# Biases carried by TensorE, expert weights applied after the product, and reordered waits in an eight-stage fp32 transformer kernel

### Which function is being tuned?

```python
# block 2, 8 experts, each token's gate found from integer ids (products: "experts0")
h = relu(einsum('edi,bsi->bsed', proj_in, x));  o = einsum('eid,bsed->bsei', proj_out, h)
out = einsum('bsei,bse->bsi', o, gate)
# block 3: attention with scaled scores, then a mixture where each token takes ONE of 8 experts ("slots")
x = ln(src + attn, n1_g, n1_b)
wts = softmax(top_2(x @ moe_gate_w + moe_gate_b));  chosen = max(top_2 indices)
def expert(W1, B1, G, Bt, W2, B2, rsc):
    hh = gelu(ln(x @ W1 + B1, G, Bt))
    return (hh @ W2 + B2) * rsc + x
moe = expert[chosen](x) * sum(wts)
out = ln(x + moe, n2_g, n2_b)          # then layernorm(input + out)
# blocks 4 and 5: rotary and cross attention
# block 6: ("experts1") 8 routed experts of width 128, six of eight weighted by their softmax score, and a shared one of width 256
y = sum_e(topk_w[e] * (silu(x @ w_gate[e]) * (x @ w_up[e])) @ w_down[e])
y = y + (silu(x @ ws_gate) * (x @ ws_up)) @ ws_down
```

### What was edited?

- Experts0: the first products of a group of tokens wait for that group's low parts, not for all four groups'.
- Slots: both biases enter PSUM by a product of a 2-row matrix of ones with the bias's high and low parts. These parts are made once, by POOL, at the start of the second attention, and stored to a DRAM tensor; a tile loads its two rows of them where it loaded the biases broadcast to 128 rows. The normalised hidden tile is written by ACT. DVE joins operations in pairs, takes the factor of `x1` from POOL, and has a new order of work; POOL too.
- Experts1: the expert's weight is multiplied in by DVE after the out product, into `yg` in SBUF, four operations a unit; the spreading transposes, their copies and the second product of the hidden values go. Gate and up banks are doubled, tokens' high parts are copied from PSUM directly, the router's chain and the layer norm are cut up among the units, and the loops over groups are unrolled.

Where many lines went (VectorE's part of slots, experts1), only the new ones are shown; the old ones stand above.

```diff
+bias_parts = dram("bias_parts_dram", [E, 2, HID + D])
...
+        pool.memset(pair[:].bitcast(F32), 1.0).then_inc(init, 1)
...
+            pool.dma_start(bias[:], t["b12"]).then_inc(bias_loaded, 16)
+            pool.wait_ge(bias_loaded, 16)
+            pool.tensor_copy(biash[:], bias[:]).then_inc(bias_split, 1)
+            pool.wait_ge(bias_split, 1)
+            pool.tensor_tensor(biasl[:], bias[:], biash[:].bitcast(F32), ALU.subtract).then_inc(bias_split, 1)
+            pool.wait_ge(bias_split, 2)
+            for i, part in enumerate((biash, biasl)):
+                pool.dma_start(bias_parts[:, i, :], part[:].bitcast(F32)).then_inc(bias_stored, 16)
...
+                pe.wait_ge(e_xTl, KT * (g + 1))
...
-            pe.wait_ge(e_xTl, KT * NGR)
...
-                wait(sp, t_end, n * 6 - 21)
+                wait(sp, t_end, n * 5 - 18)
                 sp.dma_start(rowt[i][:], routed[bass.ds(n * P, P), :]).then_inc(t_loaded[i], 16)
-                sp.dma_start(b1t[i][:], t["b1"][bass.ds(e, 1)].rearrange("a n -> (a n)").partition_broadcast(P)).then_inc(t_loaded[i], 16)
-                sp.dma_start(b2t[i][:], t["b2"][bass.ds(e, 1)].rearrange("a n -> (a n)").partition_broadcast(P)).then_inc(t_loaded[i], 16)
+                sp.dma_start(biast[i][:].bitcast(F32), bias_parts[bass.ds(e, 1)].rearrange("a p n -> (a p) n")).then_inc(t_loaded[i], 16)
                 sp.dma_start(part[i][:], t["par"][bass.ds(e, 1)].rearrange("a p n -> (a p) n")).then_inc(t_loaded[i], 16)
...
-                    pool.wait_ge(t_h, n * 4 + 4)
-                    wait(pool, t_hn, n)
-                    pool.tensor_tensor(rs1[:], var1[:], minus_half[:, 0:1], ALU.pow).then_inc(t_rs1, 1)
                 if c:
                     n, i, turn = c
-                    pool.wait_ge(t_loaded[i], turn * 64 + 64)
-                    wait(pool, t_end, n * 6 - 3)
+                    x1r, wsum = rowt[i][:, 0:D], rowt[i][:, 2 * D:2 * D + 1]
+                    pool.wait_ge(t_loaded[i], turn * 48 + 48)
+                    pool.wait_ge(t_y, n * 6 + (Y_C - 3))
+                    pool.sem_inc(passed, 1)
+                    pool.tensor_scalar(w1[:], wsum, 1.0, None, ALU.add).then_inc(t_w1, 1)
+                    pool.wait_ge(t_w1, n + 1)
+                    pool.sem_inc(passed, 1)
+                    pool.tensor_scalar(xw[:], x1r, w1[:], None, ALU.mult).then_inc(t_xb, 1)
+                    wait(pool, t_end, n * 5 - 3)
                     pool.tensor_tensor(xpb[:], rowt[i][:, D:2 * D], n2b[:], ALU.add).then_inc(t_xb, 1)
                 if d:
                     n, i, turn = d
-                    pool.wait_ge(t_end, n * 6 + 6)
+                    pool.wait_ge(t_end, n * 5 + 5)
                     wait(pool, t_z, n)
                     pool.tensor_tensor(rs3[:], var3[:], minus_half[:, 0:1], ALU.pow).then_inc(t_rs3, 1)
-                    pool.wait_ge(t_y, n * 7 + (Y_C + 7))
-                    pool.tensor_tensor(rs2[:], var2[:], minus_half[:, 0:1], ALU.pow).then_inc(t_rs2, 1)
+                if a:
+                    n, i, turn = a
+                    pool.wait_ge(t_h, n * 3 + 3)
+                    wait(pool, t_hn, n)
+                    pool.tensor_tensor(rs1[:], var1[:], minus_half[:, 0:1], ALU.pow).then_inc(t_rs1, 1)
                 if d:
                     n, i, turn = d
...
                     pool.indirect_dma_start(out=x3_rows[:, :], out_offset=bass.IndirectOffsetOnAxis(
                         ap=token[i][:, 0:1], axis=0), in_=z[i % 2][:], in_offset=None,
                         bounds_check=TOK - 1, oob_is_err=False).then_inc(t_sent[i], 16)
+                if c:
+                    n, i, turn = c
+                    pool.wait_ge(t_y, n * 6 + (Y_C + 6))
+                    pool.tensor_tensor(rs2[:], var2[:], minus_half[:, 0:1], ALU.pow).then_inc(t_rs2, 1)
...
+                    wait(pe, t_hn, n - 1)
+                    pe.matmul(HB[i % 2][:], pair[:], biast[i][:, 0:HID], start=True, stop=False)
                     pe.wait_ge(t_xT_kept, n + 1)
-                    wait(pe, t_h, n * 4 - 7)
                     for k in range(KT):
                         ins = pe.matmul(HB[i % 2][:], xTt[:, k, :], wa[:, k, bass.ds(e, 1), :].rearrange("p a n -> p (a n)"),
-                                        start=k == 0, stop=k == KT - 1)
+                                        start=False, stop=k == KT - 1)
...
+                    pe.wait_ge(t_y, n * 6 + (Y_C - 9))
+                    pe.matmul(OB[i % 2][:, 0:D], pair[:], biast[i][:, HID:HID + D], start=True, stop=False)
                     for k in range(HC):
                         pe.wait_ge(t_gelu, n * HC + (k + 1))
                         ins = pe.matmul(OB[i % 2][:, 0:D], hT[:, k, :], wb[:, bass.ds(e, 1), k, :].rearrange("p a n -> p (a n)"),
-                                        start=k == 0, stop=k == HC - 1)
+                                        start=False, stop=k == HC - 1)
...
+                if a:
+                    n, i, turn = a
+                    act.wait_ge(t_shift, n + 1)
+                    wait(act, t_hT_made, n - 1)
+                    act.activation(hn[i % 2][:], HB[i % 2][:], ACT.Identity, scale=rs1[:], bias=shift1[:]).then_inc(t_hn, 1)
...
+                if d:
+                    n, m, turn = d
+                    end = chain(t_end, n * 5)
+                    dve.wait_ge(t_rs2, n + 1)
+                    end(lambda: dve.scalar_tensor_tensor(ng[:], res[:], mv2[:, 0:1], n2g[:], ALU.subtract, ALU.mult))
+                    dve.wait_ge(t_xb, n * 2 + 2)
+                    end(lambda: dve.scalar_tensor_tensor(w3[:], ng[:], rs2[:], xpb[:], ALU.mult, ALU.add))
+                    end(lambda: dve.bn_stats(st3[:], w3[:]))
+                    end(lambda: aggregate(mv3, st3))
+                    end(lambda: dve.tensor_scalar(var3[:], mv3[:, 1:2], EPS, None, ALU.add))
                 if a:
                     n, i, turn = a
...
+                    first = chain(t_h, n * 3)
                     dve.wait_ge(t_h_made, n + 1)
+                    first(lambda: dve.bn_stats(st[:], HB[i % 2][:]))
+                    first(lambda: aggregate(mvt, st))
+                    first(lambda: dve.tensor_scalar(var1[:], mvt[:, 1:2], EPS, None, ALU.add))
+                if c:
+                    n, i, turn = c
+                    dve.tensor_copy(token[i][:], rowt[i][:].bitcast(U32)[:, 2 * D + 1:2 * D + 2]).then_inc(t_y, 1)
+                    dve.tensor_tensor(rw[:], rowt[i][:, 2 * D:2 * D + 1], part[i][:, 2 * HC:2 * HC + 1], ALU.mult).then_inc(t_y, 1)
+                    middle = chain(t_y, n * 6, Y_C + 2)
+                if d:
+                    n, m, turn = d
+                    dve.wait_ge(t_rs3, n + 1)
+                    wait(dve, t_sent[(m - 2) % 4], (turn + (1 if m >= 2 else 0)) * 16)
+                    dve.tensor_scalar(z[m % 2][:], w3[:], mv3[:, 0:1], rs3[:], ALU.subtract, ALU.mult).then_inc(t_z, 1)
+                if a:
+                    n, i, turn = a
+                    dve.wait_ge(t_rs1, n + 1)
                     wait(dve, t_hn, n)
...
+                    dve.scalar_tensor_tensor(shift1[:], mvt[:, 0:1], -1.0, rs1[:], ALU.mult, ALU.mult).then_inc(t_shift, 1)
                 if c:
                     n, i, turn = c
...
                     dve.wait_ge(t_o_made, n + 1)
...
+                    dve.wait_ge(t_xb, n * 2 + 1)
+                    dve.wait_ge(t_y, n * 6 + (Y_C + 2))
+                    middle(lambda: dve.scalar_tensor_tensor(res[:], OB[i % 2][:, 0:D], rw[:], xw[:], ALU.mult, ALU.add))
                     middle(lambda: dve.bn_stats(st2[:], res[:]))
...
                     middle(lambda: aggregate(mv2, st2))
                     middle(lambda: dve.tensor_scalar(var2[:], mv2[:, 1:2], EPS, None, ALU.add))
...
+    def gate_up(k):
+        return bank[4 + 2 * (k % 2)], bank[5 + 2 * (k % 2)]
+    def out_bank(k, b):
+        pair = 1 if k < SHARED else k % 2
+        return bank[2 * pair + b // 2][:, (b % 2) * D:(b % 2 + 1) * D]
+    def accumulated(g, k):
+        return g * ACCS + k
...
+            def in_products(g, k):
+                n = g * UNITS + k
+                def product(o, high, low):
                     for i in range(KT):
                         pe.matmul(o[:], high[:, i, k, :], xTh[:, i, :], start=i == 0, stop=False)
                         pe.matmul(o[:], high[:, i, k, :], xTl[:, i, :], start=False, stop=False)
                         ins = pe.matmul(o[:], low[:, i, k, :], xTh[:, i, :], start=False, stop=i == KT - 1)
                     return ins
+                if k == 0:
+                    pe.wait_ge(f_xTl, g * KT + KT)
+                    pe.wait_ge(f_xT_kept, g * KT + KT)
+                if g == 0:
+                    pe.wait_ge(f_wlo, 3 * k + 3)
+                wait(pe, f_silu, n - 1)
+                product(gate_up(k)[0], w7gh, w7gl).then_inc(f_gate_made, 1)
+                wait(pe, f_hid, n - 1)
```

(171 more changed lines are left out.)

219 lines of the change are left out of this document (51 added, 168 removed).

### What did one profiled run look like?

One profiled execution on the slowest core, in us unless ns is written; L12 is line 12 of the kernel. 1 busy time (PEld: TensorE's weight loads), 2 busy tenths in 40 slices (PEclk: granted clock), 3 DMA queues, 4 the chain that ended last, 5 costly groups with the idle time before them and its releaser, 6 DMA issues. The chain is left out here.

```text
span 1747.0 us, 32560 instructions
## 1 busy us (share of the span) xinstructions
PE 1506.0 (86%) x9820; PEld 1138.4 (65%) x9843; DVE 1211.4 (69%) x2540; ACT 784.3 (45%) x2075; POOL 400.1 (23%) x474
## 2 busy tenths in 40 slices
PE   6999979999999789999607665899978999699997
PEld 4666669999888656666504443466646766487776
DVE  4888854545554668888128997699977999545554
ACT  4676622222222167777102221576756777333332
POOL 1222131111110123223033554121212222440000
PEclk9999979999999989999658997899998999799999
DMA  4200020000000180000333331000003000000000
GB/s 170 85 24 18 19 100 25 25 16 32 12 24 0 48 347 19 24 18 13 106 136 91 112 114 43 16 23 21 24 16 121 27 27 26 25 13 24 24 0 25
DMA packets 58954, 88.73 MB, mean 51 GB/s; under 512 B 9662, under 2 KB 45375, under 8 KB 58112
## 3 DMA queue, kind: packets, MB, share of 16 engines
q1 hardware_dynamic: 55008, 75.41, 13.3%
q0 software_dynamic: 3872, 12.41, 1.9%
HBM read 62.81 MB, written 25.90 MB: 51 GB/s over the span
## 5 line engine op out<-in xcount | busy, mean ns | idle before, releaser
L545 ACT ACTIVATE probs<-bank,negmax 128x128 f32<-128x128 f32 x1024 | 288.3, 385 | 81.0 <-DVE negmax L703 74.6
L743 POOL TENSOR_TENSOR qlow<-qk,qhigh 128x512 fp32r<-128x512 f32 x64 | 84.8, 1325 | 539.6 <-ACT qhigh L589 539.6
L929 ACT ACTIVATE hid_high<-bank 128x512 fp32r<-128x512 f32 x128 | 76.5, 598 | 277.5 <-PE bank L882 277.5
L959 DVE SCALAR_TENSOR_TENSOR hid_low<-bank,hid_high 128x512 fp32r<-128x512 f32 x128 | 87.7, 689 | 141.7 <-ACT hid_high L929 139.1
L703 DVE TENSOR_REDUCE negmax<-bank 128x4 f32<-128x512 f32 x256 | 171.9, 686 | 18.4 <-PE bank L519 17.0
L699 DVE COPY probsT<-bank 128x512 f32<-128x512 f32 x256 | 169.5, 685 | 14.5 <-PE bank L419 12.7
L419 PE MATMUL bank<-ident,probs 128*128 128x128 f32 x1024 | 150.3, 280 | 0.0
L896 PE MATMUL bank<-wb_high,hid_high 128*128 128x256 f32 x512 | 144.3, 282 | 0.0
L898 PE MATMUL bank<-wb_high,hid_low 128*128 128x256 f32 x512 | 144.2, 282 | 0.0
L897 PE MATMUL bank<-wb_low,hid_high 128*128 128x256 f32 x512 | 144.1, 281 | 0.0
L518 PE MATMUL bank<-kdiag,qhT 128*128 128x512 f32 x256 | 132.2, 517 | 2.5 <-ACT probs L545 2.2
(11 more groups left out here) (261 smaller groups left out, 3466.5 us busy)
## 6 DMA issues: line engine op xcount, KB each, us to landing
x_dram<-xo SPq DMA_DIRECT2D x48, 128.0 KB, 1.7
x<-x_dram SPq DMA_DIRECT2D x48, 128.0 KB, 2.0
routed_dram<-fill POOLq DMA_DIRECT2D x1, 5934.0 KB, 28.9
t_row<-routed_dram SPq DMA_DIRECT2D x23, 258.0 KB, 2.7
t_b<-in_b SPq DMA_DIRECT2D x23, 256.0 KB, 3.2
w_raw<-in_wa SPq DMA_DIRECT2D x8, 512.0 KB, 3.3
w_raw<-in_wb SPq DMA_DIRECT2D x8, 512.0 KB, 3.2
wa<-in_wa SPq DMA_DIRECT2D x1, 4096.0 KB, 18.9
```

The costliest lines, as they stand in the source:

```text
L545: ins = act.activation(probs[g][:, r, :], SB[g % 2][:, r * P:(r + 1) * P], ACT.Exp, bias=negmax[:, g, r:r + 1])
```

### How fast was the old version?

| what | value |
|---|---|
| median of 3 runs (range) | 1763.41 us (1760.72 to 1768.72) |
| the profiled execution, its span | 1748.83 us, 1747.0 us |
| busy share PE, DVE, ACT, POOL | 86%, 69%, 45%, 23% |
| slots, window 940 to 1100 us | PE busy 104.20, DVE 134.12, POOL 77.77 us of 160, granted clock 0.89 |
| experts1, window 1649 to 1702 us (one group) | PE busy 48.97, DVE 30.04, ACT 20.45 us of 53, clock 1.00 |
| experts1, window 1530 to 1547 us | PE busy 14.87, POOL 17.00 us of 17, clock 0.90 |
| write of `fill` to `routed_dram`, 5934 KB | 28.9 us from issue to landing |
| write of `w3` in successive steps of slots, start | 1001.35, 1008.12, 1015.14 us |
| `rstdg` of successive groups of experts1, start | 1592.06, 1645.77, 1699.11 us |

### What did the forecast say?

The prediction took slots to be bound by DVE and a load loop nearly tying, then PE, and experts1 by PE with DVE nearly tying. Its terms, 22 + 24 + 1 - 18 = 29 us, gave 1734 us, range 1710 to 1752.

### What happened to the run time?

New time over old: 0.9767, so faster.

| | kernel before | changed kernel |
|---|---|---|
| median (range) | 1764.15 us (1760.72 to 1768.72), 4 runs | 1723.31 us (1720.49 to 1726.29), 4 runs |
| ratio to before, 95% interval | | 0.9767 (0.9736 to 0.9798) |
| profiled execution, its span | 1748.83 us, 1747.0 us | 1720.96 us, 1719.1 us |

The medians lie 40.8 us apart, the two profiled executions 27.9 us. Why these two differ had to be explained too. By the stage starts in the two traces the 27.9 us split up as follows.

The account below looks back on a forecast made before the run.

Parts of the forecast that it names:

- 22 us from slots: Slots: a shorter DVE chain, lighter loads and a shorter chain behind the product save about 1 us in each of 23 tiles.
- 24 from experts1: Experts1: without the spreading transposes PE has less work, DVE nearly ties, and 6 us a group is saved, 24 us.
- 1 from experts0: Experts0: its earlier start gives 1 to 2 us, counted as 1 in the sum.
- 18 lost at the second attention's start: Second attention: POOL's bias load queues behind the 5.9 MB fill, delaying the start 16 to 26 us; 18 us counted.
- the work that the prediction named: Experts1: PE loses the spreading transposes, 4.8 us a group, leaving it 44.4 us of work.
- The forecast of 6 us a group: Experts1: a group goes from 53.5 us to about 47 us, counted as 6 us saved.
- DVE's series of operations: Experts1: 3.7 us in series per routed unit on DVE; with router, norm and splits 47 us a group.
- the tail and the weight splits on POOL stay: Experts1: the tail and POOL's weight splits were taken as unchanged, with no gain counted for them.
- the 29 of the forecast: Whole kernel: the predicted net gain, 22 + 24 + 1 - 18 = 29 us.
- the loop through the loads: Slots: a tile's loads, transposes, out product and DVE's next operations form a loop nearly tying with DVE; step 6.8 to 7.0 us.
- PE's own sum: Slots: two small products add some 0.3 us to PE, whose total work then binds the step at about 5.9 us.

### Why was the prediction right, and where its steps missed?

The forecast was 1734 us, range 1710 to 1752, and faster with 0.92. The time is 1723.31 us. Its terms were 22 us from slots, 24 from experts1, 1 from experts0, and 18 lost at the second attention's start.

**The main cause is experts1: 33.6 of the 40.8 us.** With the old experts1 put back alone, the kernel took 1756.89 us instead of 1723.31. About half of that, 18 us, is the work that the prediction named: two group periods got 6.6 and 6.3 us shorter (53.7 and 53.3 to 47.0 us) and the last group 5.0 (42.1 to 37.2). PE lost the spreading transposes, 4.8 us a group. In the two traces it is busy for 45.5 us of a group's 47.0, where it was for 48.9 of 53.3, so about half of the gain is idle time of PE that went. The forecast of 6 us a group held for the steady groups, but its reason did only in part: it took the 47 us from DVE's series of operations, and DVE, busy for 35.3 us and waiting 6.9 us for ACT's cast, has some room left, where PE has hardly any.

**The other half, 17 us, was missed: the stage's start.** The prediction kept it unchanged ("the tail and the weight splits on POOL stay"), since the profiled execution of before shows a smooth one. Most executions of before are not like it. POOL splits 60 weight parts there without a gap, and DVE instructions that read and write SBUF can stand behind it. With the old experts1 put back, a cast that takes 0.43 us beside a paused POOL stood for 15.02 us, and the first group's variance reached POOL's power 97.3 us after the stage's start, where it took 79.9 with the new form and 80.6 in the smooth execution. With two waits in POOL's splits, nothing else, the kernel before took 1742.97 us instead of 1762.72. The new form takes its tokens' parts straight from PSUM and starts PE ahead of the router; that it is held up less for this reason is read from its code and traces, and no run tested it. It still lost 7.53 us to one such instruction, and with POOL paused it took 1715.25 us. The step that failed is the choice of the one trace as the typical start. The hint stood in the table: 1748.83 us against 1763.41. With POOL paused in both kernels the change is worth 27.7 us (1742.97 - 1715.25), close to the 29 of the forecast: what the forecast left out is mostly this stall.

That POOL's instructions hold DVE up is shown by the two runs that paused POOL. The Trainium skill has a rule for it, "SBUF — State Buffer", section "Who interferes with whom": DVE and GpSimd share a port pair, casts are among the DVE instructions that can take it, and "Whoever issues first gets the shared pair for the whole instruction". The traces agree on the blocking and differ on its length: the cast stood for 15.02 us behind about 30 POOL instructions of at most 0.77 us, not behind one. What decides when DVE is let in stays open: the same cast took 0.73 us in one execution and 15.02 in another, and in the kernel before with the two waits, POOL worked for 26 us without a gap behind the second one while no DVE instruction took over 1.30.

**Second attention: right.** The bias load was taken to queue behind the fill of 5.9 MB and to cost 18 us. It waited 17.0 us, and with the load issued ahead of the fill the kernel took 1710.73 us, 12.6 us less. The stretch from the stage's first load to the first scattered row grew by 14.3 us in the two traces. Over the eight traces it took 272.4 to 273.8 us where no load waited and 288.1 to 290.4 where one did, 16.7 us more on average, so the term was 1 to 5 us too large. The Trainium skill, "DMA: Bandwidth & Descriptors", section "Two DMAs through the same engine are not ordered", says that descriptors of one queue of one DMA engine start in order. The load, issued 1.73 us behind the fill, was there 0.3 us after the fill's 19.0 us were over, which agrees.

**Slots: the sum held, the step behind it did not.** The forecast took 1 us off each of 23 steps: DVE and the loop through the loads were said to nearly tie, and PE's own sum to bind next at 5.9 us. The step fell from 6.83 to 6.38 us (means of four), 10 us in 23 tiles where 22 were counted. PE does not bind: without its two bias products the step stayed at 6.36 us, and 1725.38 us came out. What binds, by the timeline, is DVE's series of operations with POOL's power in it, for which DVE waits 0.72 and 0.21 us a tile. DVE's busy time did fall as forecast, from 147.70 to 107.44 us in the stage or 1.75 us a tile; but of a step it now stands idle for about 1.7 us, where it was 0.4, and 0.93 of that is for POOL. The operations that now do two things in one are also longer: `w3` takes 0.62 us instead of 0.42, beside a POOL multiply of 0.94, and `ng` 0.49 instead of 0.41. Nor did the loads tie in a steady step: with two of four loads left out of the old slots the steps stayed at 6.66 to 7.17 us. They cost in another way, in single steps of 7.7 to 8.7 us with a low clock of PE (below), some 5 to 10 us a run. From the first scattered row to the third attention it took 191.0 us instead of 208.1 in the two traces, 17.1 less: 11.7 between the first and the last scatter of results, and 5.4 in the first filling of the pipeline (52.0 to 46.6 us). Another execution of the old slots took 213.0 us, which makes it 22.

**Experts0: undersized.** 4.7 us instead of 1. In the trace of before PE waits 1.88 us for the low parts, and the granted clock is 0.80 from 235 to 240 us and 0.86 from 240 to 245; after the change it is 1.00 from 235 us on. No run has this part alone.

The forecast came out 11 us too high, and nearly all of that is experts1, 33.6 us for a term of 24. The range held by its width: the last and the first group brought less than 6 us each (5.0 and, with POOL paused in both kernels, 2.1), the stage's start, which no term had, brought 17, and that slots reached its 22 by other parts than the one named was luck.

### What carries over to other kernels?

When the profiled execution is faster than the median of the runs by more than their spread (here 15 us below 1763.41, with a spread of 8), the trace doesn't show the typical case: look for the stage that differs before pricing anything. A long gapless series of GpSimd instructions, such as weight splits at a stage's start, can hold a DVE instruction up for as long as some 30 of its own; two waits in it gave back 15 to 20 us in the old kernel and 8 us in the new one. And a small load that an engine waits for is issued ahead of a big transfer on the same queue, not behind it: that was worth 12.6 us here.

### What did the runs show of the hardware?

- A DVE cast that takes 0.43 us beside a paused POOL stood for 15.02, 14.54 and 0.73 us in three executions (the old experts1 put back, the old slots with fewer bias loads, the kernel before), beside a POOL that splits weights without a gap, 28 instructions in 14.00 us. DVE operations that read PSUM, such as the hidden product, kept their 0.69 us beside the same POOL.
- A GpSimd-issued load of 24 KB took 17.6 us to landing behind a write of 5.9 MB and had landed within 3.4 us ahead of it.
- After PE had waited 1.99 us for a load in slots, the granted clock of the 10 us window was 0.83 and the next out product took 2.86 us instead of 1.99. In the two traces of the old slots with all loads, the slow out products of the full pipeline (2.62 to 3.78 us) came behind waits of 1.80 to 3.08 us, but waits of 1.97 and 2.46 us had the usual 1.99 us behind them too. The long steps (7.7 to 8.7 us) vanished with half of the loads, and over the stage the clock was 0.94 instead of 0.92 and 0.85. That the wait for the loads brings the clock down is a guess from these rows; no run holds everything else equal.
